# Homes of the lent rows in two chunks: a gather kernel for embedding bags, with five lent members in one unit

## The chip, the cores and the metric

The kernel runs on one core of a Trainium2 chip. The metric is the device time of one execution in microseconds. Three runs of the kernel before gave a median of 4086.54 us (4085.58 to 4087.01).

## The reference

The reference looks up 26 fields x 8 members of each of 2048 samples in one table, sums the 8 rows of a field, and puts the 26 x 64 sums through three residual blocks and a linear head. All of it is float32.

```python
pooled = emb_table[x].sum(axis=2)            # x: 2048 x 26 x 8, table 125000 x 64
feat = pooled.reshape(x.shape[0], -1)        # 2048 x 1664
for w1, b1, w2, b2 in ...:                   # hidden sizes 1024, 1024, 512
    h = jax.nn.relu(feat @ w1 + b1)
    feat = jax.nn.relu(h @ w2 + b2 + feat)
return jax.nn.sigmoid(feat @ lin_w + lin_b)
```

## The kernel before

**Passes.** The 2048 samples are cut into ten passes: seven wide ones (numbers 0 to 6) of 256 samples in two units of 128, one narrow one (7) of 128, and two half ones (8 and 9) of 64 samples each. In a half pass the 128 partitions hold each sample twice, with four members each. The 1664 features are 13 chunks of 128, and a chunk is two fields. All engines run through the passes side by side, tied only by semaphores.

**Gather (POOL, line 300).** A fill is one field of one unit (in a half pass both fields): eight indirect DMAs, here called columns, each bringing one table row of 256 bytes to each of 128 partitions. A wide pass has 52 fills. Fills of chunks 0 to 11 go in turn into 12 slots of the tile `rows`; a slot is free again once DVE has pooled the fill before in it (semaphore `fills_pooled`). Chunk 12, the last, has its own place, the homes in the tile `shared`: one for each unit, with a part for each field.

**Lent rows.** Of each fill in a home POOL brings only part of the members. The others are fetched row by row, 256 bytes to one partition, by plain DMAs: those of the first field by SP (line 801), those of the second by ACT (line 683), 128 DMAs for one member of one unit. Each block of 32 is preceded by a load of 32 row addresses into registers (line 277). Before, each lends 4 of 8 members in every unit of wide and narrow passes, and ACT 2 of 4 in the half passes. That leaves POOL 400 columns in a wide pass, 200 in the narrow one and 102 in each half one.

**ACT** runs, for each pass p, `fetch(p)` (the lent rows) and then `finish(p-1)` (the sigmoid of the pass before and the store of the result). In the last pass it also shares the small vector work with DVE (`help_last`).

**SP** runs `stage(p)`: the lent rows of pass p, and between each 16 of them a part of the weights. The weights are 12 pieces of 4 parts, in a ring of 4 slots; part 4j is loaded only when PE has used piece j of the pass before (`next_part`, `piece_used`). It also loads the indices POOL needs: `idx_a` (chunks 0 to 6) and `idx_b` (chunks 7 to 12) of the next pass, each after the last use of the present ones.

**DVE** sums the eight members of a fill (lines 358 and 363), copies the turned chunks, and does bias, residual and relu behind the matmuls. During the matmuls of pass p it pools the first 19 fills of pass p+1, spread evenly (`fills_due`); the rest follow in `pool_and_copy`. In front of the two half passes nothing is pooled early. `copy_logits(p)` waits for `prob_ready`, which ACT raises in `finish(p-1)`.

**PE** turns each chunk, accumulates the first matrix chunk by chunk (`first_matrix`), and then does the five others (`later_matrix`, line 632).

## Time and profile before

| | us |
|---|---|
| median of three runs | 4086.54 |
| the profiled execution, whole | 4085.37 |
| its span, first to last instruction | 4083.5 |
| POOL busy | 3023.9 (74%), 3210 instructions |
| PE busy | 2169.5 (53%) |
| DVE busy | 833.5 (20%) |
| ACT busy, DMA issue not counted | 23.9 (1%) |
| DMA engines, mean over the span | 112 GB/s |

Instructions that only issue a DMA on SP or ACT are not counted as busy, so SP and ACT look idle in the table though both issue row after row; their timelines show it. On POOL the indirect DMA is counted, for the 0.94 us in which it is worked on, and 0.30 us of idle time put down to "issue" stands in front of each. The 26% that POOL seems idle are almost all of this kind.

### The profile page before, as it was taken

How to read it: one execution, taken by the hardware profiler on the slowest of the kernel's cores; microseconds unless marked ns; L12 is line 12 of the kernel's file. 1: busy time of each engine (PE TensorE's matmuls, PEld its weight loads, DVE VectorE, ACT ScalarE, POOL GpSimd, SP SyncE). 2: the span in 40 equal slices, each digit the busy share in tenths (PEclk: the TensorE clock that was granted, in tenths of full speed). 3: DMA queues.
4: the chain of work that ended last, by engine and by line, in shares of the span. 5: the costliest groups of instructions: out<-in, count | busy, mean ns of one | idle time of the engine just before them, and what ended most of it. 6: DMA issues, size and time to landing. Idle time of an engine off the chain costs nothing.

```text
span 4083.5 us, 60206 instructions
## 1 busy us (share of the span) xinstructions
PE 2169.5 (53%) x9960; PEld 1751.2 (43%) x9960; DVE 833.5 (20%) x1468; ACT 23.9 (1%) x56; POOL 3023.9 (74%) x3210
## 2 busy tenths in 40 slices
PE   0031296513965139651496415954168531797987
PEld 0020185412854138530484304843157421685844
DVE  0011121211212122121221212212122111223331
ACT  0000000000000000000000000000000000000001
POOL 7777777777777777777777777777777777777771
PEclk9965598756987569775798757977589765898998
DMA  2332153431534325342253522444234442446895
GB/s 66 71 67 45 29 146 96 128 79 37 147 92 130 72 45 150 88 136 60 63 136 87 146 46 76 131 93 140 38 92 123 105 128 29 138 124 219 301 379 191
DMA packets 281807, 456.21 MB, mean 112 GB/s; under 512 B 95574, under 2 KB 128998, under 8 KB 281382
## 3 DMA queue, kind: packets, MB, share of 16 engines
q1 hardware_dynamic: 162112, 344.52, 27.4%
q0 software_dynamic: 102528, 105.19, 11.8%
q10 hardware_dynamic: 16742, 2.26, 1.9%
q14 instruction: 332, 2.72, 0.2%
q8 instruction: 93, 1.52, 0.2%
HBM read 451.66 MB, written 0.01 MB: 111 GB/s over the span
## 4 chain that ended last, share of the span: by engine, by line
POOL 53%; issue 20%; SPq 12%; PE 11%; DMA 3%; DVE 1%; POOLq 0%; DVEq 0%; ACT 0%
POOL rows L300 50%; SPq L801 9%; PE sums L632 6%; POOL shared L300 3%; SPq L277 2%; PE sums L543 2%; DMA weights<-in_w 1%; PE first_sum L530 1%; DMA rows<-in_emb_table,idx_b 1%; SPq L760 1%; DMA shared<-in_emb_table,idx_b 1%; PE first_sum L543 0%; DVE pooled L363 0%; PE sums L567 0%; PE first_sum L585 0%
## 5 line engine op out<-in xcount | busy, mean ns | idle before, releaser
L300 POOL DMA_INDIRECT rows<-in_emb_table,idx_a x1792 | 1691.0, 944 | 551.7 <-issue 546.8
L300 POOL DMA_INDIRECT rows<-in_emb_table,idx_b x1280 | 1207.7, 943 | 390.7 <-issue 387.6
L632 PE MATMUL sums<-hidden,weights 128*128 128x256 f32 (+1 forms) x4160 | 911.8, 380 | 177.7 <-DMA weights<-in_w 177.0
L632 PEld LDWEIGHTS sums<-hidden,weights 128*128 128x128 f32 x4160 | 772.4, 197 | 318.0 <-issue 214.4
L506 PE MATMUL turned<-ident,pooled 128*128 128x128 f32 x195 | 53.0, 367 | 1253.5 <-DVE pooled L363 1223.3
L363 DVE TENSOR_REDUCE pooled<-rows 128x64 f32<-128x512 f32 x360 | 363.3, 1017 | 1412.0 <-DMA rows<-in_emb_table,idx_b 1151.5
L530 PE MATMUL first_sum<-feat,weights 128*128 128x256 f32 (+1 forms) x1664 | 469.8, 450 | 297.2 <-DVE feat L376 220.3
L632 PE MATMUL sums<-feat,weights 128*128 128x256 f32 (+1 forms) x2496 | 539.6, 381 | 131.4 <-DMA weights<-in_w 131.4
L506 PEld LDWEIGHTS turned<-ident,pooled 128*128 128x128 f32 x195 | 28.9, 177 | 1276.8 <-DVE pooled L363 1239.3
L632 PEld LDWEIGHTS sums<-feat,weights 128*128 128x128 f32 x2496 | 470.4, 199 | 199.2 <-issue 136.1
L530 PEld LDWEIGHTS first_sum<-feat,weights 128*128 128x128 f32 x1664 | 377.4, 243 | 370.9 <-issue 119.6
L399 DVE SCALAR_TENSOR_TENSOR sums<-sums,vecs,feat 128x256 f32<-128x256 f32 (+1 forms) x312 | 148.5, 476 | 759.7 <-PE sums L632 750.8
L408 DVE TENSOR_SCALAR hidden<-sums,vecs 128x256 f32<-128x256 f32 (+1 forms) x96 | 44.8, 467 | 565.6 <-PE sums L632 560.5
L300 POOL DMA_INDIRECT shared<-in_emb_table,idx_b x132 | 124.5, 944 | 40.2 <-issue 39.6
L403 DVE TENSOR_SCALAR feat<-sums 128x256 f32<-128x256 f32 (+1 forms) x312 | 127.2, 408 | 10.7
L376 DVE COPY feat<-turned 128x256 f32<-128x256 f32 (+2 forms) x130 | 47.2, 365 | 222.7 <-PE turned L506 211.0
L645 PE MATMUL first_sum<-feat,vecs 128*1 128x256 f32 (+1 forms) x208 | 58.7, 370 | 0.9 <-DVE feat L403 0.2
L363 DVE TENSOR_REDUCE pooled<-shared 128x64 f32<-128x512 f32 x30 | 30.5, 1015 | 118.3 <-DMA shared<-in_emb_table,idx_b 105.6
L543 PE MATMUL sums<-weights,hidden 128*64 128x384 f32 x320 | 54.5, 491 | 0.0
L543 PE MATMUL first_sum<-weights,feat 128*64 128x512 f32 x104 | 35.8, 778 | 5.7 <-DVE feat L376 5.7
L543 PE MATMUL sums<-weights,feat 128*64 128x256 f32 (+1 forms) x416 | 34.7, 327 | 0.0
L439 DVE COPY hidden<-sums 64x384 f32<-64x384 f32 (+2 forms) x30 | 14.2, 473 | 92.4 <-PE sums L543 92.0
(48 smaller groups left out, 266.3 us busy)
## 6 DMA issues: line engine op xcount, KB each, us to landing
shared<-in_emb_table ACTq DMA_DIRECT2D x8192, 0.2 KB
shared<-in_emb_table SPq DMA_DIRECT2D x7680, 0.2 KB
weights<-in_w SPq DMA_DIRECT2D x140, 768.0 KB
weights<-in_w SPq DMA_DIRECT2D x70, 1024.0 KB
weights<-in_w SPq DMA_DIRECT2D x80, 896.0 KB
weights<-in_w SPq DMA_DIRECT2D x100, 384.0 KB
rows<-in_emb_table,idx_a POOLq DMA_INDIRECT x1792
weights<-in_w SPq DMA_DIRECT2D x50, 512.0 KB
```

The costliest lines, as they stand in the source:

```text
L277: _, vals = nc.values_load_multi_w_load_instructions(lent_at[f][n:n + 1, bass.ds(p * LOADED, LOADED)], engines=[engine], min_val=0, max_va ...
L300: return pool.indirect_dma_start(out=to[:, at * DIM:(at + 1) * DIM], out_offset=None, in_=table, in_offset=bass.IndirectOffsetOnAxis(ap=id ...
L363: nc.vector.tensor_reduce(out=pooled[:, g, u, f * DIM:(f + 1) * DIM], in_=source.rearrange("p (b d) -> p d b", b=BAG), axis=AX_X, op=ALU.a ...
L376: nc.vector.tensor_copy(feat[:, k - 1, 0:N], turned[:, (k - 1) % 2, 0:N]).then_inc(feat_copied, 1)
L399: nc.vector.scalar_tensor_tensor(out=total, in0=total, scalar=vecs[:, col:col + 1], in1=feat[:, m, 0:N], op0=ALU.add, op1=ALU.add).then_in ...
L403: nc.vector.tensor_scalar_max(feat[:, m, 0:N], total, 0.0).then_inc(feat_ready, 1)
L506: last = nc.tensor.transpose(turned[:, k % 2, u * P:(u + 1) * P], pooled[:, k, u, :], ident[:, :])
L530: last = nc.tensor.matmul(first_sum[:, m, 0:N], block_of(j, k, m), feat[:, k, 0:N], start=(k == 0 and m % PER_BANK == 0), stop=(k == CHUNK ...
L543: return nc.tensor.matmul(part_sum(i, x)[g * HALF_N:(g + 1) * HALF_N, 0:part.blocks * P], inputs[:, k, 0:HALF_N], weights[:, part.piece % ...
L632: last = nc.tensor.matmul(sums[:, bank, 0:N], block_of(j, k, m), inputs[:, k, 0:N], start=(k == 0), stop=(k == ROWS[i] - 1))
L645: last = nc.tensor.matmul(first_sum[0:1, 0, 0:N], vecs[:, col:col + 1], feat[:, k, 0:N], start=(k == 0), stop=(k == CHUNKS - 1))
L801: sp.dma_start(lent_home(u, 0, b, j * LOADED + s), row_of(at[s])).then_inc(sp_landed[u][j], 16)
```

## The change

The homes are now in two chunks. In a wide pass unit 0 has its home at chunk 7 (home 0) and unit 1 its home at chunk 12 (home 1). The narrow pass uses home 0 at chunk 12, pass 8 home 1 and pass 9 home 0. A home is free once DVE has pooled the last fill in it (`home_freed`), and SP and ACT wait for each home by itself, so they fetch rows into it ahead of the pass.

ACT now lends five members in unit 1 of each wide pass and three in each half pass; SP lends two in pass 8 and none in pass 9. `fetch(8)` stands ahead of `finish(6)`, and `fetch(9)` ahead of `finish(7)`. SP's stage has its weights at another place among its rows: between 0.4 and 0.92 of the rows of a wide pass (before: from the first row to 0.75), and from 0.6 to 0.98 in the narrow pass, whose stage holds the rows of pass 8 too. `idx_b` of a pass is loaded by its own stage instead of the one before, and `idx_a` of the next pass at the stage's end.

```diff
-Kind = namedtuple("Kind", "units members lent")
-WIDE = Kind(2, 8, (4, 4))
-NARROW = Kind(1, 8, (4, 4))
-HALF = Kind(1, 4, (0, 2))
+
+
+Kind = namedtuple("Kind", "units members homes lent")
+WIDE = Kind(2, 8, ((0, 7), (1, 12)), ((4, 4), (4, 5)))
+NARROW = Kind(1, 8, ((0, 12),), ((4, 4),))
+HALVES = [Kind(1, 4, ((1, 12),), ((2, 3),)), Kind(1, 4, ((0, 12),), ((0, 3),))]
+HOMES = 2
...
-    return list(product(range(kind.units), range(kind.lent[f]), range(QUARTERS)))
+    return [(u, b, j) for u in range(kind.units) for b in range(kind.lent[u][f]) for j in range(QUARTERS)]
...
+    def home_of(kind, g, u):
+
+        home, chunk = kind.homes[u]
+        return home if g == chunk else None
+
+    def in_slots(kind):
+
+        return [n for n, (g, u, _) in enumerate(fills(kind)) if home_of(kind, g, u) is None]
...
+    def home_freed(p, home, f):
+
+        def place(kind):
+            return max(n for n, (g, u, h) in enumerate(fills(kind))
+                       if home_of(kind, g, u) == home and (h == f or kind in HALVES))
+
+        if not isinstance(p, int):
+            return fills_before(p) + (BASE - len(fills(WIDE)) + place(WIDE) + 1)
+        for q in reversed(range(p)):
+            if any(home == used for used, _ in KINDS[q].homes):
+                return BASE + fills_before(q) + place(KINDS[q]) + 1
+        return BASE
+
+    def slot_freed(p, kind, m):
+
+        if m >= SLOTS:
+            return fills_before(p) + (BASE + in_slots(kind)[m - SLOTS] + 1)
+        kind_before = KINDS[p - 1] if isinstance(p, int) and p else WIDE
+        return fills_before(p) + (BASE - len(fills(kind_before)) + in_slots(kind_before)[m - SLOTS] + 1)
...
-                    if g == LAST:
-
-                        pool.wait_ge(fills_pooled, BASE + fills_before(p))
+                    home = home_of(kind, g, u)
+                    if home is not None:
+                        fields = range(FPC) if kind in HALVES else (f,)
+                        pool.wait_ge(fills_pooled, home_freed(p, home, fields[-1]))
                         pool.sem_inc(fills_begun, 1)
-                        for h in range(FPC) if kind is HALF else (f,):
+                        for h in fields:
                             col = ((g - g0) * FPC + h) * kind.members
-                            for b in range(kind.lent[h], kind.members):
-                                column(shared[:, u, h, :], b, idx, u, col + b).then_inc(pool_landed[u][h], 16)
+                            for b in range(kind.lent[u][h], kind.members):
+                                column(shared[:, home, h, :], b, idx, u, col + b).then_inc(pool_landed[home][h], 16)
                     else:
-                        freed = n - SLOTS + 1 - (0 if n >= SLOTS else homes_before)
-                        pool.wait_ge(fills_pooled, fills_before(p) + (BASE + freed))
+                        m = in_slots(kind).index(n)
+                        pool.wait_ge(fills_pooled, slot_freed(p, kind, m))
                         pool.sem_inc(fills_begun, 1)
                         col = ((g - g0) * FPC + f) * kind.members
                         for b in range(BAG):
-                            column(rows[:, n % SLOTS, :], b, idx, u, col + b).then_inc(rows_landed[n % SLOTS], 16)
+                            column(rows[:, m % SLOTS, :], b, idx, u, col + b).then_inc(rows_landed[m % SLOTS], 16)
...
             def fetch(p, kind):
-
-                act.wait_ge(fills_pooled, BASE + fills_before(p))
-                act.sem_inc(act_fetch_begun, 1)
                 for n, (u, b, j) in enumerate(loads_of(kind, 1)):
+                    home, _ = kind.homes[u]
+                    if (b, j) == (0, 0):
+                        act.wait_ge(fills_pooled, home_freed(p, home, 1))
+                        act.sem_inc(act_fetch_begun, 1)
                     at = rows_at(ACT_ENGINE, 1, p, n)
                     for s in range(LOADED):
-                        act.dma_start(lent_home(u, 1, b, j * LOADED + s), row_of(at[s])
-                                      ).then_inc(act_landed[u][j], 16)
+                        act.dma_start(lent_home(home, 1, b, j * LOADED + s), row_of(at[s])
+                                      ).then_inc(act_landed[home][j], 16)
...
-            for p in range(WIDE_PASSES, PASSES):
-                fetch(p, KINDS[p])
-                finish(p - 1, KINDS[p - 1])
+            assert PASSES == WIDE_PASSES + 3
+            fetch(PASSES - 3, NARROW)
+            fetch(PASSES - 2, KINDS[-2])
+            finish(PASSES - 4, WIDE)
+            fetch(PASSES - 1, KINDS[-1])
+            finish(PASSES - 3, NARROW)
+            finish(PASSES - 2, KINDS[-2])
...
-            def stage(p, kind, after, before_it, over):
-
-
-
-                sp.wait_ge(fills_pooled, BASE + fills_before(p))
-                sp.sem_inc(sp_fetch_begun, 1)
+            def stage(p, kind, rows, before_it, first, last):
+
+
+                loads = [(q, of, n, load) for q, of in rows for n, load in enumerate(loads_of(of, 0))]
                 parts = (WSLOTS if before_it is None else PIECE_COUNT) * PARTS
-                loads = loads_of(kind, 0)
                 steps = len(loads) * 2
                 loaded = 0
 
@@ -795,40 +829,45 @@
                             next_part(before_it, part // PARTS, part % PARTS)
                     return due
 
-                for n, (u, b, j) in enumerate(loads):
-                    at = rows_at(SP_ENGINE, 0, p, n)
+                def load_second_half():
+
+                    sp.wait_ge(fills_pooled, fills_before(p) + BASE)
+                    load_idx(p, kind, 1)
+
+                for step, (q, of, n, (u, b, j)) in enumerate(loads):
+                    home, _ = of.homes[u]
+                    if (b, j) == (0, 0):
+                        if u == 1 and before_it is not None:
+                            load_second_half()
+                        sp.wait_ge(fills_pooled, home_freed(q, home, 0))
+                        sp.sem_inc(sp_fetch_begun, 1)
+                    at = rows_at(SP_ENGINE, 0, q, n)
                     for s in range(LOADED):
-                        sp.dma_start(lent_home(u, 0, b, j * LOADED + s), row_of(at[s])
-                                     ).then_inc(sp_landed[u][j], 16)
+                        sp.dma_start(lent_home(home, 0, b, j * LOADED + s), row_of(at[s])
+                                     ).then_inc(sp_landed[home][j], 16)
                         if s % (LOADED // 2) == LOADED // 2 - 1:
-                            step = 2 * n + s // (LOADED // 2) + 1
-                            loaded = load_due(min(parts, int(parts * step / (over * steps))))
-                    if n == len(loads) * 3 // 4 and after is not None:
-                        sp.wait_ge(fills_pooled, fills_before(p) + (BASE + IDX_HALF * len(fills(kind)) // CHUNKS))
-                        load_idx(after, kind_after(p), 0)
+                            share = (2 * step + s // (LOADED // 2) + 1) / steps
+                            loaded = load_due(max(loaded, min(parts, int((share - first) / (last - first) * parts))))
+                    if kind is NARROW and (q, n) == (p, len(loads_of(of, 0)) - 1):
+                        load_second_half()
+                if not loads:
+                    load_second_half()
                 loaded = load_due(parts)
-                if after is not None:
-                    if not loads:
-                        sp.wait_ge(fills_pooled, fills_before(p) + (BASE + IDX_HALF * len(fills(kind)) // CHUNKS))
-                        load_idx(after, kind_after(p), 0)
-
-                    sp.wait_ge(fills_pooled, fills_before(p) + (BASE + len(fills(kind))))
-                    load_idx(after, kind_after(p), 1)
-
-            def kind_after(p):
-                return KINDS[p + 1] if isinstance(p, int) else WIDE
+                if not (isinstance(p, int) and p == PASSES - 1):
+                    sp.wait_ge(fills_pooled, fills_before(p) + (BASE + IDX_HALF * len(fills(kind)) // CHUNKS))
+                    load_idx(p + 1, KINDS[p + 1] if isinstance(p, int) else WIDE, 0)
 
             load_idx(0, WIDE, 0)
             load_idx(0, WIDE, 1)
             sp.wait_ge(lent_at_ready, FPC)
-            stage(0, WIDE, 1, None, 0.75)
+            stage(0, WIDE, [(0, WIDE)], None, 0, 0.75)
             sp.wait_ge(lent_at_ready, 2 * FPC)
-            with sp.Fori(1, WIDE_PASSES - 1) as p:
-                stage(p, WIDE, p + 1, p - 1, 0.75)
-            stage(WIDE_PASSES - 1, WIDE, WIDE_PASSES, WIDE_PASSES - 2, 0.75)
-            stage(WIDE_PASSES, NARROW, WIDE_PASSES + 1, WIDE_PASSES - 1, 1)
+            with sp.Fori(1, WIDE_PASSES) as p:
+                stage(p, WIDE, [(p, WIDE)], p - 1, 0.4, 0.92)
+            assert PASSES == WIDE_PASSES + 3
+            stage(PASSES - 3, NARROW, [(PASSES - 3, NARROW), (PASSES - 2, KINDS[-2])], PASSES - 4, 0.6, 0.98)
             for p in range(HALF0, PASSES):
-                stage(p, HALF, p + 1 if p + 1 < PASSES else None, p - 1, 1)
+                stage(p, KINDS[p], [], p - 1, 0, 1)
```

`gather`, the DVE's waits (`landed_by`) and the layout of the lent indices follow `homes` in the same way.

**On POOL, the first chunk with idx_b (chunk 7) of a wide pass.** A row is one instruction, or several alike; "waits" is the semaphore in front of it. Before:

```order
L323 REGISTER_ALU [waits idx_b_loaded]
L300 DMA rows<-in_emb_table,idx_b 128x64 [waits fills_pooled]
L300 DMA rows<-in_emb_table,idx_b 128x64 x7
L323 REGISTER_ALU
L300 DMA rows<-in_emb_table,idx_b 128x64 [waits fills_pooled]
```

Now:

```order
L344 REGISTER_ALU [waits idx_b_loaded]
L330 DMA shared<-in_emb_table,idx_b 128x64 [waits fills_pooled]
L330 DMA shared<-in_emb_table,idx_b 128x64 x3
L344 REGISTER_ALU
L330 DMA shared<-in_emb_table,idx_b 128x64 [waits fills_pooled]
L330 DMA shared<-in_emb_table,idx_b 128x64 x3
L352 REGISTER_ALU
```

The two fills of unit 0, of four columns each, now stand here; at the end of the pass two home fills are left, of four and three columns.

**On ACT, the end of the passes.** From the rows of the narrow pass on, before:

```order
L277 TENSOR_LOAD lent_at
L683 DMA shared<-in_emb_table 1x256 x32
L694 ACTIVATE prob<-logits,head_bias 1x128 [waits logits_copied]
L698 DMA out<-prob 1x128 [waits prob_ready]
L277 TENSOR_LOAD lent_at [waits prob_stored,fills_pooled]
L683 DMA shared<-in_emb_table 1x256 x32
```

Now:

```order
L307 TENSOR_LOAD lent_at
L715 DMA shared<-in_emb_table 1x256 x32
L726 ACTIVATE prob<-logits,head_bias 1x256 [waits logits_copied]
L730 DMA out<-prob 1x256 [waits prob_ready]
L307 TENSOR_LOAD lent_at [waits prob_stored,fills_pooled]
L715 DMA shared<-in_emb_table 1x256 x32
```

The rows of pass 9 stood behind the result of the narrow pass (128 samples); now they stand behind that of wide pass 6 (256 samples), and the results of passes 7 and 8 behind them.

**On SP, the weights of a wide pass.** Before they begin with the first rows of the stage:

```order
L277 ISA [waits fills_pooled]
L277 TENSOR_LOAD lent_at
L801 DMA shared<-in_emb_table 1x256 x16
L760 DMA weights<-in_w_1 128x3x512 [waits first_piece_used]
L801 DMA shared<-in_emb_table 1x256 x16
L760 DMA weights<-in_w_1 128x3x512
```

Now, from the fourteenth block of rows on:

```order
L846 DMA shared<-in_emb_table 1x256 x16
L797 DMA weights<-in_w_1 128x3x512 [waits first_piece_used]
L797 DMA weights<-in_w_1 128x3x512
L846 DMA shared<-in_emb_table 1x256 x16
L797 DMA weights<-in_w_1 128x3x512
L307 ISA
L307 TENSOR_LOAD lent_at
```

The first part moved behind the first 432 of the stage's 1024 rows, and the parts stand closer together.

## Rows read from the trace of the kernel before

**Rows 1.** The page's chain of waits, shares of the span by engine.
```profile
POOL 53%; issue 20%; SPq 12%; PE 11%; DMA 3%; DVE 1%; POOLq 0%; DVEq 0%; ACT 0%
```

**Rows 2.** Groups by line: the columns into slots (busy us, mean ns, idle before).
```profile
L300 POOL DMA_INDIRECT rows<-in_emb_table,idx_a x1792 | 1691.0, 944 | 551.7 <-issue 546.8 <-DVE pooled L358 2.8 <-DVE pooled L363 2.1
L300 POOL DMA_INDIRECT rows<-in_emb_table,idx_b x1280 | 1207.7, 943 | 390.7 <-issue 387.6 <-DVE pooled L363 2.7 <-DVE pooled L358 0.3
```

**Rows 3.** Timeline of POOL (start us, us, what, idle before).
```profile
3.97 1.10 POOL L300 DMA_INDIRECT rows<-in_emb_table,idx_a  x1 [2.50 <-issue]
...
3500.68 0.94 POOL L300 DMA_INDIRECT rows<-in_emb_table,idx_a  x1 [0.30 <-issue]
...
3880.27 0.94 POOL L300 DMA_INDIRECT rows<-in_emb_table,idx_a  x1 [2.82 <-DVE pooled L358]
...
4006.35 0.94 POOL L300 DMA_INDIRECT shared<-in_emb_table,idx_b  x1 [0.30 <-issue]
```

**Rows 4.** Timeline of DVE: homes pooled, logits of passes 7 and 8.
```profile
504.76 1.01 DVE L363 TENSOR_REDUCE pooled<-shared 128x64 f32<-128x512 f32 x1 [3.97 <-DMA shared<-in_emb_table,idx_b]
...
3863.48 0.28 DVE L384 COPY logits<-first_sum 1x128 f32<-1x128 f32 x1 [0.47 <-PE first_sum L645]
...
3953.93 0.21 DVE L384 COPY logits<-first_sum 1x64 f32<-1x64 f32 x1 [0.43 <-PE first_sum L607]
...
4008.92 1.02 DVE L358 TENSOR_REDUCE pooled<-shared 128x128 f32<-128x512 f32 x1 [6.40 <-issue]
```

**Rows 5.** Timeline of ACT's queue, by pass and in two stretches of pass 1.
```profile
8.32 423.18 ACTq L683 DMA_DIRECT2D shared<-in_emb_table  x1024
...
508.19 433.45 ACTq L683 DMA_DIRECT2D shared<-in_emb_table  x1024
...
549.84 298.02 ACTq L683 DMA_DIRECT2D shared<-in_emb_table  x697
...
874.83 50.39 ACTq L683 DMA_DIRECT2D shared<-in_emb_table  x123
...
943.64 0.26 ACTq L698 DMA_DIRECT2D out<-prob  x1
...
3505.15 210.54 ACTq L683 DMA_DIRECT2D shared<-in_emb_table  x512
...
3883.76 99.32 ACTq L683 DMA_DIRECT2D shared<-in_emb_table  x256
```

**Rows 6.** Timeline of SP's queue, passes 0, 1, 7 and 8.
```profile
347.37 88.45 SPq L801 DMA_DIRECT2D shared<-in_emb_table  x224
...
514.30 0.40 SPq L760 DMA_DIRECT2D weights<-in_w  x1
...
736.08 0.36 SPq L760 DMA_DIRECT2D weights<-in_w  x1
...
3742.77 5.49 SPq L801 DMA_DIRECT2D shared<-in_emb_table  x16
...
3757.49 0.34 SPq L746 DMA_DIRECT2D idx_b<-in_half_idx  x1
3757.95 107.75 SPq L760 DMA_DIRECT2D weights<-in_w  x48
3873.06 0.34 SPq L746 DMA_DIRECT2D idx_a<-in_half_idx  x1
```

**Rows 7.** Timeline of PE: matrix 1 of pass 0, and its last piece.
```profile
517.17 45.06 PE L632 MATMUL sums<-hidden,weights 128*128 128x256 f32 x208
...
750.48 3.78 PE L632 MATMUL sums<-hidden,weights 128*128 128x256 f32 x8 [10.39 <-DMA weights<-in_w]
```

**Rows 8.** DMA issues near 3873 us and near 3701 us (KB, us to landing).
```profile
idx_a<-in_half_idx SPq DMA_DIRECT2D x1, 28.0 KB, 6.4
...
idx_a<-in_half_idx SPq DMA_DIRECT2D x1, 28.0 KB, 17.2
```

**Rows 9.** One wide stage (busy us of PE, PEld, DVE, ACT, POOL; granted clock; DMA share).
```profile
500.00:1000.00 500.00, 267.05 (x1092) 219.32 (x1092) 101.42 (x165) 1.79 (x2) 377.94 (x401) 0.77 0.38 97
```

More of the change, by code:

```diff
@@ L120, in rows_before, with landed_by, kept, lent @@
     def rows_before(p):
-        return before(p, lambda kind: (len(fills(kind)) - in_homes(kind)) // SLOTS * BAG * 16)
-    def landed_by(p, of, u, f):
-        return before(p + 1, lambda kind: of(kind, f) if u < kind.units else 0)
-    def kept(kind, f):
-        return kind.members - kind.lent[f]
-    def lent(kind, f):
-        return kind.lent[f]
-    BASE = SLOTS + in_homes(WIDE)
-    HALF_N = samples_of(HALF)
+        return before(p, lambda kind: len(in_slots(kind)) // SLOTS * BAG * 16)
+    def landed_by(p, of, home, f):
+        return before(p + 1, lambda kind: sum(of(kind, u, f) for u in range(kind.units)
+                                              if kind.homes[u][0] == home))
+    def kept(kind, u, f):
+        return kind.members - kind.lent[u][f]
+    def lent(kind, u, f):
+        return kind.lent[u][f]
+    BASE = len(fills(WIDE))
+    def home_freed(p, home, f):
[13 more added lines that the diff above has]
+        return fills_before(p) + (BASE - len(fills(kind_before)) + in_slots(kind_before)[m - SLOTS] + 1)
+    HALF_N = samples_of(HALVES[0])
+    HALF_MEMBERS = HALVES[0].members
     GROUPS = P // HALF_N
```

91 lines of the change are left out of this document (46 added, 45 removed).

## The prediction

> **What bounds the kernel now.** I first read the page's chain of waits: of the span of 4083.5 us POOL has 53% and "issue" 20% [rows 1]. Then the groups by line: on POOL nearly all idle time before a column is "issue", 546.8 and 387.6 us, and only 8 us are waits for DVE [rows 2]. The timeline of POOL gives the pace: from 3.97 to 3500.68 us there are 7 x 400 = 2800 columns, so 1.2488 us a column, and the last pass runs at (4006.35 - 3880.27) / 101 = 1.2483 [rows 3]. So the pace is the same beside busy and idle neighbours. All 3204 columns at 1.2488 put the last one at 3.97 + 3203 x 1.2488 = 4003.9 us; it starts at 4006.35. The 2.5 us between are one stop, 2.82 us of idle time in front of the column at 3880.27 where 0.30 is usual [rows 3]: POOL starts pass 9 when its idx_a has landed (issued at 3873.06, 6.4 us on the way [rows 6, 8]). The row names DVE as releaser, but the slot it would need was pooled soon after 3863.48 [rows 4]. Behind the last column lie 77.15 us: landing, the pooling at 4008.92 [rows 4] and the last pass's matrices. POOL is thus the bound from end to end, and each column is worth 1.249 us as long as everything else still arrives in time.
>
> **What goes.** A wide pass has 399 columns instead of 400, pass 8 has 99 instead of 102, pass 9 has 101 instead of 102, and the narrow pass keeps 200. That is 7 + 3 + 1 = 11 columns, 3193 left, and 11 x 1.2488 = 13.7 us. New pass starts on POOL ("start" below is POOL's first column of the pass): pass 1 at 3.97 + 399 x 1.2488 = 502.3, pass 7 at 3491.9, pass 8 at 3741.7, pass 9 at 3.97 + 3092 x 1.2488 = 3865.3, last column 3990.1. The order of the columns costs POOL nothing by itself: the number of waits is the same, and a wait already met does not show in the pace.
>
> **ACT, the engine that takes the work.** It issues 9344 rows instead of 8192: 1152 in a wide pass, 512 in the narrow one, 384 in each half one. Its price per row depends on its neighbours [rows 5]: 0.413 us over pass 0 (423.18 / 1024), 0.4233 over pass 1, 0.4276 in the stretch of pass 1 in which SP also issues weights (298.02 / 697), 0.410 when SP issues rows only (50.39 / 123), 0.411 in the narrow pass, 0.388 when SP issues only weights (99.32 / 256). The narrow stage has 1.5 parts of weights per 16 rows, about as dense as the new wide stages (48 parts in 0.52 x 1024 = 532 rows, 1.44), and is no dearer, so denser weights add nothing. In the new wide stage SP issues weights in less than half of the 498 us, so I take 0.415, and keep 0.4276 and 0.388 as ends. One `finish` costs about 4.6 us: rows end at 941.6, the store is issued at 943.64 [rows 5] and taken as 2 us on the way. Then pass 0 takes 8.3 + 1152 x 0.413 = 484, and its rows are needed with the last home at 502. A wide pass takes 1152 x 0.415 + 4.6 = 483 of 498 us, so ACT gains 15 us on POOL in each: wide rows end at 484 + 6 x 483 = 3382, the narrow ones at 3592, those of pass 8 at 3750 (homes are free by then: home 1 since 3495, home 0 since 3744). `finish(6)` and pass 9's 384 rows at 0.40 bring ACT to 3908, and `finish(7)` to 3912. Needed: those rows at 3992, and `finish(7)` when DVE reaches `copy_logits(8)`, some 76 us after pass 9's start as before (3953.93 less 3880.3 - 2.5 = 3877.8 [rows 3, 4]), 3941. Both have room, so the added 1152 rows cost nothing. Without that room DVE would stand in front of `copy_logits(8)`; even 25 us of it would still be caught up before the last column.
>
> **SP.** Its rows without weights cost 88.45 / 224 = 0.395 us, a block of 16 with one part costs (736.08 - 514.30) / 31 = 7.15 us, or 0.447 a row [rows 6]; with 1.44 parts 0.46. In the settled state the stage starts when chunk 7 of the pass before is pooled, 293 us into it, that is 205 us ahead of the start. It issues 480 rows by 14 us ahead of the start and then waits for piece 1 of the pass before, until its first matrix is done at start + 14 (PE's later matrices begin at 517.17, start of pass 1 at 503.6 [rows 3, 7]). The other 464 rows with weights and 80 without take 213 + 32 us, to start + 259, with some 10 us of waits for pieces. idx_a for the next pass may be loaded at start + 283: it fits. The weights of the running pass's matrices arrive sooner than before (two thirds of the parts by start + 155 instead of 240), and PE needs 208 instructions x 0.217 us per matrix of 104 blocks [rows 7], 180 us in all, so its matrices end near start + 213 and no longer wait for the weights. That is off the path.
> The one weak place is pass 1. SP leaves stage 0 at 436 [rows 6] and issues 464 rows before the fourth part: 621, which is start + 119, and landing takes 14.4 us (736.08 to 750.48 [rows 6, 7]): start + 133. Until then DVE has pooled 4 early fills; POOL's 17th fill, at start + 160, needs the fifth. PE and DVE give it 6 us after the landing, so about 20 us remain, and no later fill is closer. I put 0 us here, 10 at the upper end.
>
> **Passes 7 to 9.** The narrow pass's last home was pooled late before: idx_b of pass 8, which waits for it, was issued at 3757.49 [rows 6], while POOL had left the pass at 3.97 + 3000 x 1.2488 = 3750.4; SP had issued its rows only by 3748.3 [rows 6]. Now SP is done near 3700, and the home is pooled 2.2 us after POOL leaves it, as at 504.76 + 1.01 in pass 0 [rows 4]. That is 3743.9, 13.6 us earlier. The narrow pass's matrices run at the pace of the weights (48 parts in 107.75 us [rows 6]) and are unchanged, so `copy_logits(7)` (before 3863.48), idx_a of pass 9 (issued before at 3873.06) and its landing (3879.5) all come 13.6 us sooner: the landing at 3866. POOL wants it at 3865.3. So the stop of 2.5 us becomes about 1 to 1.5. Had the shift been only the 8.7 us by which pass 8 starts sooner, the stop would be 6.
>
> **The rule of the skill.** The DMA engines are busy 0.38 of a wide stage [rows 9], and ACT's row rises only from 0.410 to 0.4276 us when weights are issued beside it. The Trainium skill (DMA: Bandwidth & Descriptors, "Issuing engines are not separate DMA queues") says that DMAs started by several engines end on the same 16 DMA engines, and that spreading the issue saves only the sequencer's time, usually small. By it the lending would bring nothing, and the time would stay at the median of before. The trace of this kernel says otherwise: the sequencer's time is what bounds it.
>
> **The sum.** Last column: 3990.1 + 1.3 = 3991.4, against 4006.35: 14.9 us earlier. Tail as before, 77.15: span 4068.5. Around the span lie 1.9 us, and the median is 1.2 us over the profiled execution: 4086.5 - 14.9 = 4071.6. The likeliest case alone spans 4068 to 4077.
>
> **Rivals.**
> - ACT becomes the bound (slower). Place: its queue of rows, from pass 0 on. Up to the last landing it has 3992 - 8 - 32 (finishes) - 210 - 307 = 3435 us for 8064 wide rows, so it decides from 0.426 us a row, and the gain is gone at 0.428. For it: the densest stretch costs 0.4276, and now SP and ACT overlap all the time. Against: whole passes cost 0.413 and 0.423, the narrow pass with dense weights 0.411. If the dense stretches rose to 0.45 and whole passes to 0.433, the last rows would land near 4052 instead of 3994, the time 4130.
> - idx_a of pass 9 comes late (within). Pass 8 lost three columns, so POOL arrives at it sooner. For it: the same load once took 17.2 us to land [rows 8], behind queued weights. Against: at 3873.06 SP had waited for DVE and the queue was empty, and this repeats. Price 10.8 us: 4082.4. The stop of pass 1 with its 10 us gives nearly the same.
> - The transfers bound the rows, so that the lent ones save nothing: 4086.5. For it only the skill's rule; against it a DMA share of 0.38.
>
> **Chances.** Forecast 0.76; ACT the bound 0.11; a late idx_a or late weights 0.10; transfers 0.03. A measurement of this kernel tells about 0.2%, 8.2 us, from no change. Nearly all of the forecast's case is faster by that, most of the second rival is within, and a mild form of the first (0.427) is within too: faster 0.77, same 0.13, slower 0.10. Range: the forecast's own case and most of the late index: 4067 to 4083.
>
> **What would show it.** Right: POOL's last column near 3991; pass 1 starting at 502.3 and pass 7 at 3492; ACT with no gap in the wide passes, its rows at 0.41 to 0.42 us, ending near 3908; SP with a gap before each wide start; no wait on POOL over 2 us but at 3865. Wrong: waits of DVE for rows of ACT at the homes, a stop of POOL about 160 us into pass 1, or one longer than 5 us at pass 9.

## The result, and the profile after

The changed kernel takes 4107.79 us (median of 6 runs, 4105.54 to 4124.62) against 4086.56 us for the kernel before in the same comparison: a ratio of 1.006, 95% interval 1.005 to 1.007, 21 us slower. The forecast was 4071.6 us, in a range of 4067 to 4083. The profiled execution has a span of 4109.5 us where 4068.5 was forecast.

The page's chain of waits and its groups for POOL's columns into slots come first. They answer to [rows 1] and [rows 2].

```profile
SPq 45%; POOL 25%; issue 18%; PE 10%; DMA 2%; DVE 0%; POOLq 0%; ACTq 0%; ACT 0%; DVEq 0%
...
L330 POOL DMA_INDIRECT rows<-in_emb_table,idx_a x1792 | 1690.9, 944 | 576.7 <-issue 543.7 <-DVE pooled L394 28.9 <-DVE pooled L389 4.1
L330 POOL DMA_INDIRECT rows<-in_emb_table,idx_b x1280 | 1207.6, 943 | 401.7 <-issue 386.8 <-DVE pooled L394 15.0
```

The chain no longer runs over POOL (53% before) but over SP's queue (12% before, now 45%). A column costs what it cost, and the idle time "issue" is nearly unchanged. The idle time put down to DVE has grown from 8 us to 48; the usual 0.3 us in front of a column is in each of these waits. The granted clock is no cause: one of PE's matrices of 208 instructions takes 45.06 us in both kernels, in [rows 7] and below. The timeline of POOL says where the large ones are; it answers to [rows 3].

```profile
502.34 0.94 POOL L330 DMA_INDIRECT rows<-in_emb_table,idx_a  x1 [0.32 <-issue]
...
684.61 0.94 POOL L330 DMA_INDIRECT rows<-in_emb_table,idx_a  x1 [22.76 <-DVE pooled L394]
...
695.84 0.94 POOL L330 DMA_INDIRECT rows<-in_emb_table,idx_a  x1 [1.55 <-DVE pooled L394]
...
827.10 0.94 POOL L330 DMA_INDIRECT rows<-in_emb_table,idx_b  x1 [1.71 <-DVE pooled L394]
839.32 0.94 POOL L330 DMA_INDIRECT rows<-in_emb_table,idx_b  x1 [2.54 <-DVE pooled L394]
856.69 0.94 POOL L330 DMA_INDIRECT rows<-in_emb_table,idx_b  x1 [7.67 <-DVE pooled L394]
...
3526.72 0.94 POOL L330 DMA_INDIRECT rows<-in_emb_table,idx_a  x1 [0.30 <-issue]
...
3903.85 0.94 POOL L330 DMA_INDIRECT rows<-in_emb_table,idx_a  x1 [4.10 <-DVE pooled L389]
...
4028.68 0.94 POOL L330 DMA_INDIRECT shared<-in_emb_table,idx_b  x1 [0.30 <-issue]
```

Pass 1 starts at 502.34, as forecast (502.3). Five waits longer than usual, here called stops, follow in pass 1: 36.23 us of idle time less 5 x 0.30 is 34.7. Pass 7 starts at 3526.72, 34.8 behind the forecast 3491.9, so the five passes between lost nothing. One stop of 3.8 us stands at pass 9. The last column is at 4028.68 = 3.97 + 3192 x 1.2488 + 38.5. Against the forecast 3991.4 these are 37.3 us: 34.7 in pass 1, and 3.8 - 1.3 at pass 9. The last home is pooled 5.87 us behind the last column instead of 2.57, and the whole tail is 80.8 instead of 77.15. That closes the sum: 4068.5 + 37.3 + 3.7 = 4109.5.

Who was late in pass 1? Three timelines of the changed kernel: SP's queue, PE, DVE.

```profile
437.72 182.71 SPq L846 DMA_DIRECT2D shared<-in_emb_table  x432
620.48 5.06 SPq L797 DMA_DIRECT2D weights<-in_w  x2
625.64 11.86 SPq L846 DMA_DIRECT2D shared<-in_emb_table  x16
637.55 0.41 SPq L797 DMA_DIRECT2D weights<-in_w  x1
640.27 13.34 SPq L846 DMA_DIRECT2D shared<-in_emb_table  x16
653.66 0.41 SPq L797 DMA_DIRECT2D weights<-in_w  x1
```
```profile
533.50 45.06 PE L663 MATMUL sums<-hidden,weights 128*128 128x256 f32 x208
...
674.37 47.25 PE L663 MATMUL sums<-feat,weights 128*128 128x256 f32 x208 [95.81 <-DMA weights<-in_w]
```
```profile
682.38 0.48 DVE L439 TENSOR_SCALAR hidden<-sums,vecs 128x256 f32<-128x256 f32 x1 [102.83 <-PE sums L663]
682.78 1.02 DVE L394 TENSOR_REDUCE pooled<-rows 128x64 f32<-128x512 f32 x1
```

SP issues the fourth part of the piece that PE needs at 653.66, and PE begins with that piece 20.3 us after the issue ended. DVE stands 102.83 us in front of that piece's sums. Its next pooling, which frees POOL's slot, is queued behind: it begins at 682.78, and POOL goes on at 684.61.

The second disturbance does not show as a stop of POOL. It is in ACT's queue, which answers to [rows 5], and in one row of DVE.

```profile
974.95 0.26 ACTq L730 DMA_DIRECT2D out<-prob  x1
997.49 472.89 ACTq L715 DMA_DIRECT2D shared<-in_emb_table  x1152
...
1472.38 0.26 ACTq L730 DMA_DIRECT2D out<-prob  x1
1496.85 473.03 ACTq L715 DMA_DIRECT2D shared<-in_emb_table  x1152
...
3854.53 150.87 ACTq L715 DMA_DIRECT2D shared<-in_emb_table  x384
4005.44 0.40 ACT L726 ACTIVATE prob<-logits,head_bias 1x128 f32<-1x128 f32 x1 [157.81 <-issue]
```
```profile
4005.95 0.21 DVE L415 COPY logits<-first_sum 1x64 f32<-1x64 f32 x1 [29.23 <-ACT prob L726]
```

After the rows of a pass ACT stores `prob` and waits for the landing of the store. Rows end at 1470.4 and begin again at 1496.85: 26.5 us, of which the forecast had 4.6. About 17 us of it stand between the issue of the store (1472.38) and the end of ACT's wait for it (1489.79). The other 9 us are the load of the sigmoid's table (1.28 us), the sigmoid itself, and behind the wait the loop's branch and the load of 32 addresses. The seven gaps between passes are 24.1 to 28.5 us six times and 7.4 once, 166 us in all. ACT's cycle is thus 499.4 us (1496.85 - 997.49) beside POOL's 399 x 1.2488 = 498.3. ACT ends at 4005.4 instead of 3908, and DVE waits 29.23 us for it.

### The profile page after: what moved, and what is told of

It is laid out like the page before. It is cut to its first block, busy times and chain, and to the rows that moved or that the text cites. A ratio compares the mean times of both kernels' runs of the same rounds, so it can differ in the third digit from the quotient of the medians.

```text
span 4109.5 us, 63198 instructions
## 1 busy us (share of the span) xinstructions
PE 2127.8 (52%) x9960; PEld 1725.3 (42%) x9960; DVE 834.3 (20%) x1468; ACT 23.9 (1%) x56; POOL 3013.5 (73%) x3199
## 4 chain that ended last, share of the span: by engine, by line
SPq 45%; POOL 25%; issue 18%; PE 10%; DMA 2%; DVE 0%; POOLq 0%; ACTq 0%; ACT 0%; DVEq 0%
SPq L846 35%; POOL rows L330 24%; SPq L307 8%; PE sums L663 7%; SPq L797 2%; PE sums L574 1%; POOL shared L330 1%; PE first_sum L561 1%; DMA rows<-in_emb_table,idx_b 1%; DMA shared<-in_emb_table,idx_b 1%; DMA weights<-in_w 0%; PE first_sum L574 0%; PE first_sum L676 0%; DVE pooled L394 0%; PE sums L598 0%
## 5 line engine op out<-in xcount | busy, mean ns | idle before, releaser
L663 PE MATMUL sums<-hidden,weights 128*128 128x256 f32 (+1 forms) x4160 | 878.3, 371 | 31.7 <-DMA weights<-in_w 31.7
L663 PEld LDWEIGHTS sums<-hidden,weights 128*128 128x128 f32 x4160 | 751.7, 192 | 158.1 <-issue 66.1
L663 PE MATMUL sums<-feat,weights 128*128 128x256 f32 (+1 forms) x2496 | 525.6, 374 | 170.4 <-DMA weights<-in_w 170.4
L663 PEld LDWEIGHTS sums<-feat,weights 128*128 128x128 f32 x2496 | 460.7, 195 | 233.4 <-issue 170.9
L330 POOL DMA_INDIRECT shared<-in_emb_table,idx_b x121 | 114.2, 944 | 36.9 <-issue 36.9
L574 PE MATMUL sums<-weights,feat 128*64 128x256 f32 (+1 forms) x416 | 34.7, 327 | 0.0
L533 PEld LDWEIGHTS turned<-halves,pooled 128*128 128x128 f32 x52 | 9.8, 235 | 57.2 <-DVE pooled L389 45.9
```

The source lines that it names most:

```text
L330: return pool.indirect_dma_start(out=to[:, at * DIM:(at + 1) * DIM], out_offset=None, in_=table, in_offset=bass.IndirectOffsetOnAxis(ap=id ...
L574: return nc.tensor.matmul(part_sum(i, x)[g * HALF_N:(g + 1) * HALF_N, 0:part.blocks * P], inputs[:, k, 0:HALF_N], weights[:, part.piece % ...
L663: last = nc.tensor.matmul(sums[:, bank, 0:N], block_of(j, k, m), inputs[:, k, 0:N], start=(k == 0), stop=(k == ROWS[i] - 1))
```

## The experiments

Each was compared with the kernel before, which had a median of 4085.57 to 4086.70 us in these comparisons. "The changed kernel" is the one above; a "cycle" is the mean time from one of SP's loads of idx_a to the next, over the four steps from the load for pass 2 to that for pass 6, from their issue times in the trace. It is 473.8 us in the changed kernel, where SP's own work nearly alone sets it, and 500 in the kernel before, where POOL does.

**e1: weights of passes 1 and 2 issued sooner.**

```diff
-            with sp.Fori(1, WIDE_PASSES) as p:
+            stage(1, WIDE, [(1, WIDE)], 0, 0.15, 0.8)
+            stage(2, WIDE, [(2, WIDE)], 1, 0.3, 0.85)
+            with sp.Fori(3, WIDE_PASSES) as p:
                 stage(p, WIDE, [(p, WIDE)], p - 1, 0.4, 0.92)
```

> Theory A: the changed kernel loses in two places. In pass 1 POOL stops for 34.7 us, because the weights of pass 0's second matrix are issued only behind 432 of SP's rows and land late; and ACT ends its rows 97 us later than forecast, because each finish costs 24 to 28 us, not 4.6. Here only SP's weights in passes 1 and 2 stand earlier (0.15 to 0.8 and 0.3 to 0.85 of the rows), all else as changed. A: no stop in pass 1, last column near 3994, but finish(7) still near 4006, so that DVE starts pass 9's fills at 4006 and needs 21 us for them: the time falls only by 4 to 8 us, to 4100 to 4104. Rival B: the added rows of ACT crowd the queues and cause the stop themselves: it stays within 5 us of 34.7, and the time near 4107. Rival C: the late weights are the whole loss: 4107.8 - 34.7 - 3.7 = 4069.

Measured: 4116.15 us (4 runs), ratio 1.0084, 1.0067 to 1.0101. All stops of pass 1 are gone and the last column starts at 4000.69, 28 us sooner. What is left are a stop of 1.6 us at pass 8 and one of 8.5 at pass 9, both for idx_a. The time did not follow. Timelines of POOL, of ACT and of DVE at the end:

```profile
3875.83 0.94 POOL L330 DMA_INDIRECT rows<-in_emb_table,idx_a  x1 [8.79 <-DMA idx_a<-in_half_idx]
...
4000.69 0.95 POOL L330 DMA_INDIRECT shared<-in_emb_table,idx_b  x1 [0.30 <-issue]
```
```profile
3979.88 40.23 ACTq L715 DMA_DIRECT2D shared<-in_emb_table  x104
4020.17 0.40 ACT L726 ACTIVATE prob<-logits,head_bias 1x128 f32<-1x128 f32 x1 [157.16 <-issue]
```
```profile
4020.67 0.21 DVE L415 COPY logits<-first_sum 1x64 f32<-1x64 f32 x1 [65.27 <-ACT prob L726]
```

ACT's last rows end at 4020, behind POOL's last column, and DVE waits 65 us for ACT. Two bounds lay one behind the other, and removing the first alone brings nothing. The expectation had ACT done near 4006, 14 us too early, and the time, forecast as 4100 to 4104, missed.

**e2: ACT waits for its store only ahead of the next `prob`.**

```diff
+                act.wait_ge(prob_stored, p * 16 + 16)
                 nc.scalar.activation(
...
                               prob[:, 0:N]).then_inc(prob_stored, 16)
-                act.wait_ge(prob_stored, p * 16 + 16)
```

> Only ACT's wait for the landing of the stored result is moved: from right behind the store to ahead of the next sigmoid. Theory A: the gap between the rows of two wide passes falls from 24 to 28 us to about 10 (table load, sigmoid, jump of the loop, addresses), ACT's last rows end near 3910 instead of 4005, DVE no longer waits 29 us in front of copy_logits(8), but POOL's stop in pass 1 stays: 4103 to 4105. Rival B: little changes at the gaps, or a sooner ACT crowds SP more and the time rises. Rival C: the same as A for the stop, 4107 for the time.

Measured: 4105.3 us (4 runs), 1.0048, 1.0031 to 1.0065. ACT's timeline around its first store:

```profile
974.63 0.51 ACT L728 ACTIVATE prob<-logits,head_bias 1x256 f32<-1x256 f32 x1
975.30 0.26 ACTq L732 DMA_DIRECT2D out<-prob  x1
982.88 27.27 ACTq L716 DMA_DIRECT2D shared<-in_emb_table  x68
```

The gap falls to 9.6 us, ACT is done at 3930.5 and DVE no longer waits for it. POOL's stops stay (31.5 us in pass 1 and 2.5 in pass 8) and set the end. So what made the gap long was the wait for the landing of the store, some 15 to 19 us of it; the other 9.6 us stay.

**e3: both together.**

> Both edits: SP's weights earlier in passes 1 and 2, and ACT's wait for the store ahead of the next sigmoid. Theory A: both bounds are gone, last column near 3994 with only the stop of 3.8 us at pass 9, tail 77: 4072 to 4076, which is what the prediction gave, 13 us faster than before. Rival B: the crowding stays and the time is over 4086. Rival C: the same as with the weights alone.

Measured: 4095.69 us (10 runs, 4075.85 to 4103.76), 1.0017, 1.0006 to 1.0029: 20 us above what was expected. The stops of pass 1 and the wait for ACT are gone; there is one of 3.6 us in pass 3, and a new one of 24 has come at pass 8. SP's queue and POOL:

```profile
3754.85 0.40 SPq L799 DMA_DIRECT2D weights<-in_w  x1
3755.30 0.52 SPq L784 DMA_DIRECT2D idx_a<-in_half_idx  x1
```
```profile
3769.70 0.94 POOL L330 DMA_INDIRECT rows<-in_emb_table,idx_a  x1 [24.36 <-DMA idx_a<-in_half_idx]
```

The indices of pass 8 stand behind the last row of SP's narrow stage, and that stage ends at 3754.8 where the prediction had it "near 3700". In the changed kernel it ended at 3752 too, but there POOL came to pass 8 some 35 us later and did not have to wait. Against e1, where POOL was as early and the stage ended at 3726, it began 59 us later (3352 against 3293): SP's cycle is 484.9 us here and 484.4 in e2, against 473.8 in the changed kernel and 470.5 in e1, both with ACT's long gaps. What ACT gained, SP paid. It shows in SP's issue instructions that took over 1.2 us each: they come to 27 to 35 us in each of the four steps here, and to 8 to 22 in the changed kernel.

**e7: the changed order, ACT lending as before.** ACT lends four members in both units and two in the half passes, 3202 columns.

```diff
-((4, 4), (4, 5))
+((4, 4), (4, 4))
```

> The homes in two chunks, the fetching ahead and SP's new order stay, but ACT lends four members in each wide unit and two in the half passes, as before; SP still lends two in pass 8: 3202 columns. Theory A: the stop in pass 1 stays at 30 to 35 us since it comes from SP's order, ACT (1024 rows a pass) has slack and no late finish, so 3.9 + 3201 x 1.2488 + 35 + 1 + 77 + 2 = 4115 to 4119. Rival B: without the added rows the stop shrinks below 10 us, 4085 to 4092.

Measured: 4112.75 us (4 runs), 1.0062, 1.0046 to 1.0079. POOL's first stop and ACT's queue:

```profile
683.79 0.94 POOL L330 DMA_INDIRECT rows<-in_emb_table,idx_a  x1 [20.60 <-DVE pooled L394]
```
```profile
8.32 859.81 ACTq L715 DMA_DIRECT2D shared<-in_emb_table  x2048
```

The stops of pass 1 are still there, and again 34.7 us, though ACT issues an eighth fewer rows. So the added rows are not their cause. Two things are left as in the changed kernel. SP's new order puts 432 rows ahead of the first weights. And the homes are free sooner, so ACT goes from the rows of pass 0 to those of pass 1 without a pause, up to 868 us, where the kernel before had it pause from 431.5 to 508.19 [rows 5]. e1 took away the first; e4 takes away the second.

**e4: ACT pauses ahead of its rows of pass 1** until three fills of that pass are pooled.

```diff
+            act.wait_ge(fills_pooled, BASE + fills_before(1) + 3)
+            fetch(1, WIDE)
+            finish(0, WIDE)
-            with act.Fori(1, WIDE_PASSES) as p:
+            with act.Fori(2, WIDE_PASSES) as p:
```

> The changed kernel, but once, ahead of pass 1's rows, ACT also waits until DVE has pooled three fills of pass 1 (near 565 us), so its queue is idle from 487 to about 565 us. In the changed kernel SP's rows and ACT's ran unbroken from 6 to 620 us, and the packets of rows started 22 to 23 us behind their issue there. Theory A1: this backlog on the DMA side, made by two queues of rows beside POOL's columns, slows SP's rows (0.423 us), holds its first parts of weights (33 us for 32 rows with 4 parts) and their landing (20 us): with the pause the backlog falls under 12 us, SP's 432 rows take 0.40 us each, piece 4 lands 20 to 30 us sooner, and the stops of pass 1 fall from 34.7 to below 15 us. Rival A2: SP's own pace and its place for the weights decide: the stops stay at 30 to 36 us. In both ACT is later at the end, so the time says little.

Measured: 4152.71 us (one run). SP's queue in pass 1:

```profile
436.19 175.04 SPq L849 DMA_DIRECT2D shared<-in_emb_table  x432
611.28 0.94 SPq L800 DMA_DIRECT2D weights<-in_w  x2
612.32 5.63 SPq L849 DMA_DIRECT2D shared<-in_emb_table  x16
618.00 0.40 SPq L800 DMA_DIRECT2D weights<-in_w  x1
620.72 5.06 SPq L849 DMA_DIRECT2D shared<-in_emb_table  x16
625.83 0.41 SPq L800 DMA_DIRECT2D weights<-in_w  x1
```

SP's order is untouched, but with ACT silent from 483 to 568 us the 432 rows take 175.04 us instead of 182.71, and the next two blocks of 16 take 5.6 and 5.1 us instead of 11.9 and 13.3. The fourth part is issued at 625.83 instead of 653.66, PE begins with it at 635.65, and pass 1 has no stop. So the forecast's 621 is nearly the price of this order beside a quiet ACT; beside a busy one it is 28 us more. The stops need both, SP's order and two queues of rows without a pause: either taken away ends them. The time itself, of one run, is worse. POOL, no longer held in pass 1, stands 35.6 us for the indices of pass 8, as in e3, and 21.2 for those of pass 9; and ACT, which ends its rows of pass 1 some 70 us later, issues its last row at 4061, behind POOL's last column (4046).

**e8: as e3, with the first indices of both half passes loaded at 86% of SP's narrow stage.** Those of pass 9 go into the tile's unused second unit.

```diff
-                    sp.dma_start(tile[:, 0, 0:(g1 - g0) * each],
+                    sp.dma_start(tile[:, p - HALF0, 0:(g1 - g0) * each],
...
+                            if kind is NARROW and share >= 0.86:
+                                load_next_first()
```

`load_next_first` holds the wait and the load that stood at the stage's end, and in the narrow stage the load for pass 9 too. POOL waits for both loads ahead of pass 8.

> The changed kernel with the weights of passes 1 and 2 issued sooner and ScalarE's wait for its store moved behind the next pass's rows (as in e3_both), and with the indices of both half passes for groups 0 to 6 loaded together at 86% of the rows of SP's narrow stage instead of behind its last row (those of pass 9 in the unused second unit of the tile). In e3_both POOL stood 24.4 us for them, all other stops came to 3.5 us. Theory A (POOL's columns are the bound once nothing comes late, and the late index load is all that was left): that stop goes, the last column comes near 3994, 4070 to 4077 us, below before. Rival B (SP itself is late in this stage, whatever is loaded first, so the weights or second indices of the half passes are late next): 4083 to 4096.

Measured: 4069.74 us (5 runs, 4068.12 to 4073.51), 0.9962, 0.9948 to 0.9976: faster than both kernels. SP's queue and POOL's last column:

```profile
3704.24 0.94 SPq L786 DMA_DIRECT2D idx_a<-in_half_idx  x2
```
```profile
3994.32 0.94 POOL L330 DMA_INDIRECT shared<-in_emb_table,idx_b  x1 [0.30 <-issue]
```

One stop of 4.0 us is left, in pass 3. The last column stands where it should: 3.97 + 3192 x 1.2488 + 4.0 = 3994.2.

**e9: as e8, with ACT's lending as before.**

> As e8_idx_before_end, but ScalarE lends as in the kernel before, four members in each unit of wide passes and two in the half passes: 3202 columns for POOL instead of 3193. Theory A (POOL bound): 9 columns of 1.2488 us more, e8's time + 11 us, 4081 to 4088. Rival B (SP or ScalarE bound, POOL's columns are not what sets the end): within 4 us of e8, or faster, since ScalarE's queue holds fewer rows.

Measured: 4080.14 us (11 runs), 0.9987, 0.9978 to 0.9996. POOL's last column:

```profile
4001.35 0.94 POOL L330 DMA_INDIRECT shared<-in_emb_table,idx_b  x1 [0.30 <-issue]
```

That is 3.97 + 3201 x 1.2488, with no stop over 0.5 us. Nine more columns cost 10.4 us of the 11.2 that 9 x 1.2488 gives. So the lent rows do pay, close to the forecast's price, once nothing they disturb is late.

**e6 and e5: indices of both half passes in a tile of their own, loaded at the start;** e6 is that edit on the changed kernel, e5 on e3.

```diff
         idx_b = sb("idx_b", ...)
+        idx_half = sb("idx_half", [P, 2, CHUNKS * FPC * HALF_MEMBERS], r_x.dtype)
         lent_idx = [...]
```

> The changed kernel with nothing but the half passes' indices in their own tile. If idx_a ended the stop of 3.8 us at pass 9, it goes (what is left is a wait for a slot, under 1 us), and so the last column comes 3.8 us sooner; but ACT's late finish(7) holds DVE until 4006 and it needs 21 us for the fills, so the time falls by 0 to 4 us: 4104 to 4108. If the profile's releaser (DVE) was the true one, the stop stays.

> The version with the weights earlier in passes 1 and 2 and the later wait for the store, and the indices of both half passes in a tile of their own, loaded at the start. There POOL stopped 24 us at the start of pass 8 for idx_a, which SP issued only at 3755 because its narrow stage began at 3355 instead of 3293. Theory: that stop was the last one; without it the last column starts at 3990 to 3992 and the time is 4070 to 4074. Rival: SP being late holds something else (the narrow pass's weights, the slots of pass 8), which puts a stop of 10 to 20 us in its place: 4080 to 4092.

Measured: 4112.23 us for e6 (4 runs, 1.0076, 1.0057 to 1.0095) and 4125.5 us for e5 (4 runs, 1.0095, 1.0078 to 1.0111). Both missed, e6 by 4 us and e5 by over 50, though no index came late at pass 8 or 9 any more. In e6 POOL starts pass 9 with the usual 0.30 us of idle time instead of 4.10: the stop there was the wait for idx_a, and not for DVE as the row says. The stops of pass 1 are 38.6 us in e6, and its time is not told apart from the changed kernel's. SP's cycle is 482.7 us in e6 (473.8 without the tile) and 491.8 in e5 (484.9 without). In e5 SP begins its narrow stage at 3407.5 instead of 3355; weights are late in passes 3 and 9, and the second indices in pass 7. A tile that costs SP 7 to 9 us a pass in the mean was not expected. Three more kernels take it apart.

**e10: e8 with an unused tile of the same 832 bytes a partition in the same place.**

> e8_idx_before_end with an unused tile of 832 bytes a partition ahead of the indices of the lent rows, where e5_idx_own and e6_idx_own_alone had theirs; nothing is loaded into it, so only the addresses of the tiles behind it move. In both of those SP's cycle (from one load of idx_a to the next) was some 10 us longer than in the kernel they were made from (e6 482 to 484 against 473 to 475, e5 485 to 500 against 485 to 487), which nothing on SP explained. Theory A (the addresses of the homes that the rows are written to set what a row costs the queues): the cycle is 490 to 500 here, SP's narrow stage begins 30 us or more later and the time is 4080 to 4095. Rival B (it was the load itself, the missing waits of the half passes, or the chip): cycle 485 to 487, 4068 to 4074.

**e11: e5 with its tile allocated behind all others.**

> e5_idx_own with the tile for the indices of the half passes allocated behind all others, so that no other tile's address moves. Theory A (addresses): SP's cycle is back at 485 to 487, SP's narrow stage begins near 3355 and the end comes near that of e8_idx_before_end, 4070 to 4080. Rival B (load, missing waits): 4115 to 4130 as e5_idx_own.

**e12: e8 with an unused tile of 1024 bytes there.**

> e8_idx_before_end with an unused tile of 1024 bytes a partition where e10_shifted_tiles had 832: a row is 256 bytes, so that the homes move by four whole rows instead of three and a quarter. Theory A (what counts is where a row's 256 bytes begin within some power of two up to 1024, and 832 moved that): as e8_idx_before_end, SP's cycle 483 to 488, 4067 to 4075. Rival B (any tile put there, or more memory in use, does it): SP's cycle 490 to 500 and 4095 to 4125, as e10_shifted_tiles.

Measured:

| kernel | tile ahead of the homes | cycle, us | time, us | ratio to before |
|---|---|---|---|---|
| e8 | none | 485.2 | 4069.74 (5 runs) | 0.9962 [0.9948, 0.9976] |
| e10 | 832 bytes, unused | 492.6 | 4112.12 (6 runs) | 1.0059 [1.0042, 1.0077] |
| e12 | 1024 bytes, unused | 483.7 | 4069.93 (5 runs) | 0.9961 [0.9947, 0.9975] |
| e5 | 832 bytes, used | 491.8 | 4125.50 (4 runs) | 1.0095 [1.0078, 1.0111] |
| e11 | none, used tile last | 485.5 | 4072.28 (10 runs) | 0.997 [0.996, 0.9981] |

One cycle read from the rows, SP's queue in e8 and in e10:

```profile
2382.74 0.40 SPq L793 DMA_DIRECT2D idx_a<-in_r_x  x1
...
2868.47 0.40 SPq L793 DMA_DIRECT2D idx_a<-in_r_x  x1
```
```profile
2411.37 0.40 SPq L794 DMA_DIRECT2D idx_a<-in_r_x  x1
...
2908.73 0.40 SPq L794 DMA_DIRECT2D idx_a<-in_r_x  x1
```

That is 485.7 us against 497.4, the step with the largest difference; the other three differ by 2 to 11 us. Nothing but the addresses of the tiles behind it moved. Of the two moves tried, the one by 3.25 rows of 256 bytes costs and the one by four rows does not, though its tile is 23% larger. The profiled execution of e10, the slowest of its six, pays with 24 us of stops in pass 3, 7.9 at the second indices of pass 7 and 19.1 in pass 9, after SP has come to its narrow stage at 3405.6 instead of 3354.7. e5 fits this: with the indices in a tile that moves nothing (e11) it is nearly as good as e8.

The growth is in SP's long issue instructions. Those over 1.2 us come to 33 us a step in the mean in e8, 32 in e12 and 41 in e10, and all others to the same within 2 us. The packets of SP's rows do not differ: 112 to 114 ns in the mean in all three. The Trainium skill (DMA: Bandwidth & Descriptors, "How a descriptor splits into AXI transactions") says that a transaction can read less than 256 bytes but must start from a 256-byte boundary, and that the bytes fetched ahead of a descriptor's own start still cost. It tells this of reads; the homes are written, and no run here shows that it is the cause. The addresses stand in no trace. If the tiles lie behind one another as they are declared, the two index tiles of 896 and 768 bytes put e8's homes half a row behind such a boundary, counted from the first tile, and e10's three quarters, so neither would begin on one. The mechanism is open, and so is which of the tiles behind the new one it is.

## Why the prediction was wrong

**Right.** The pace of 1.2488 us a column and the 11 columns (start of pass 1 at 502.34; later e9 against e8, nine of them). ACT's rate per row: 472.89 / 1152 = 0.4105 us, a little under the 0.415 that was taken, so the first rival's rate of 0.426 was not reached. No stop in passes 2 to 8.

**The step that failed: the fourth part of the weights in pass 1.** It was put at 621, landing at 635 with "about 20 us" to spare, and was issued at 653.66, and PE began with it at 674.4. Three terms were too small. The 432 rows ahead of the first part took 0.423 us instead of 0.395 each, 12 us. The 32 rows with the first four parts took 33.2 us (620.48 to 653.66) instead of the 14.7 that 0.46 a row gives, 18.5 us. And the landing took 20.3 us instead of 14.4, 6 us. With a start 1.7 us later that is some 39 us, and PE and DVE then took 10 us instead of 6 to free the slot: 43 us where some 20 were spare, and the first stop was 22.5. Four more stops of 12.3 us together followed in pass 1, where the prediction had said that "no later fill is closer"; they went with the first in e1.

Both prices had been read where the queues were less full. By the lag of the packets (see the last section) SP's rows were 16 to 21 us behind in the stretch of [rows 6] that gave 0.395, 2 to 12 us behind in the one that gave 0.447, and 22 to 25 us here. In the kernel before both queues paused ahead of pass 1, ACT's from 431.5 to 508.19, and that had emptied them. The pause was gone with the change, and the sum did not ask what it had been worth. The prediction did allow for this place, with 10 us as the upper end; it cost 34.7. A slack of 20 us behind 199 us of queue (436 to 635) at prices from another stretch is no cover: a tenth more takes it.

**The second step: `finish` at 4.6 us.** The landing of the store was "taken as 2 us on the way"; the wait for it was about 17. The branch of the loop and the load of addresses behind it, some 7 us, had no term. With them the gap was 24.1 to 28.5 us in six of seven passes, which made ACT's cycle equal to POOL's and its end 97 us late. In this run it cost little, because POOL's stops hid it (e2 without it is only 2.5 us below); e1 shows its price, 4116 us with the stops gone. The rival "ACT becomes the bound" thus names the right engine with the wrong reason: not the rate of the rows, but a wait behind them. Before the change the gap could not be seen, since ACT had slack there.

**Smaller ones.** SP's own work was too small in the sum. Its terms for a wide stage, 480 rows, 464 with weights, 80 without and the waits for pieces, come to 445 us, and the measured cycle is 473.8. So the gap ahead of each wide start, named as a sign of being right, did not come before pass 5, and SP's narrow stage ended at 3752 instead of near 3700. That cost nothing here, and 24.4 us in e3. The stop at pass 9 was 3.8 us instead of 1.3, because idx_a was issued at 3896.26, 2 us later than the forecast 3873.06 - 13.6 plus the 34.7 by which all had slipped; that the prediction was right to blame idx_a there, e6 shows. The tail was 3.7 us longer.

**The rule weighed.** The kernel's transfers did not bound it, and the lent rows pay by POOL's columns (e9 against e8, 10.4 us). What the prediction had set aside shows all the same: the queues of SP and ACT hinder one another. By the Trainium skill (DMA: Bandwidth & Descriptors, "Issuing engines are not separate DMA queues") DMAs started by several engines interleave on the same DMA engines. The trace agrees in this: with ACT's gaps shortened by 16 us a pass, SP's cycle grows from 473.8 to 484.4 us, and with an eighth fewer of ACT's rows (e9 against e8) it falls from 485.2 to 474.3.

## What to carry to other kernels

A move of work into an engine's slack has to be summed at the prices of full queues, not at those of a stretch where the queues drained between bursts, and every wait that the slack was hiding, here the landing of a 1 KB store, has to be given its full size first. And where the change lets an engine start sooner, the pause that it used to make may have been what emptied a queue for another. Where several things are late one behind the other (weights in pass 1, ACT's store, the indices of pass 8), a repair alone measures as little or nothing: from the changed kernel's ratio of 1.006, sooner weights gave 1.0084, the later wait 1.0048, both 1.0017, and with the indices 0.9962. In this kernel the small and urgent loads, the indices of the half passes, paid once they stood ahead of the bulk in their queue (e8).

## What the runs showed of the hardware

- Two queues that issue 256-byte rows without a pause build up a backlog. Matching the n-th row issued with the n-th 256-byte packet, packets start 22 to 25 us behind their issue near 600 us in the changed kernel, on SP's queue and on ACT's, and about 1 us behind on SP's in e4, after ACT's pause. In the passes after, with ACT's gaps, it is mostly 5 to 16 us. What is issued behind them waits with them: weights were there after 20.3 us (9.4 in e4), and the store of `prob`, issued at 974.95, had its packet start at 987.0.
- The backlog comes back to the issuing engine. In pass 1 ten of SP's issue instructions took over 1.2 us, up to 7.7 us for one, 32.9 us together, most of them directly behind a part of the weights. In the kernel before it was 1.5 us in that pass, and with ACT paused (e4) 10.6.
- A shift of SP's and ACT's homes, and of all other tiles declared behind the indices, by 832 bytes cost 42 us of 4070, and one by 1024 bytes nothing. Why is open.
